# Fewer filler matmuls, rotary tables in an earlier transfer, and a query transpose copied in two halves

## What was changed

Two of four filler matmuls ahead of the mixing go. The cosine and sine columns move from the transfer `tables` to `latent_w`, and what is left of `tables` is issued behind the second half of the query weights. The transposes of tile 1's queries are split into two halves in two banks, with a semaphore and a ScalarE copy for each; the scores begin behind the first copy, and wait for the second at their middle.

```diff
-LATENT = {"wc": NP * P, "wk": F}
-TABLES = {"cos": D, "sin": D, "ident": P, "wv": F}
+LATENT = {"wc": NP * P, "wk": F, "cos": D, "sin": D}
+TABLES = {"ident": P, "wv": F}
...
+        def ps_tq_half(n): return bank(T - 1, (DD, A)[n])[:, 0:NC // 2 * P]
...
             sp.dma_start(wq_sb[:, 0:NP // 2, :], wq[:, 0:NP // 2, :]).then_inc(wq_in[0], 16)
+            sp.dma_start(wq_sb[:, NP // 2:NP, :], wq[:, NP // 2:NP, :]).then_inc(wq_in[1], 16)
             sp.dma_start(tables_sb[:, :], tables).then_inc(tables_in, 16)
-            sp.dma_start(wq_sb[:, NP // 2:NP, :], wq[:, NP // 2:NP, :]).then_inc(wq_in[1], 16)
...
-            def turn_sum(t, parts, rot, part_sin, acc, turned):
-
-                pe.wait_ge(parts, t + 1)
-                for c in range(NC):
-                    cols = slice(c * P, (c + 1) * P)
-                    pe.matmul(acc[:, cols], rot[:, t, cols], table("ident"), start=True, stop=False, is_transpose=True)
-                    mm = pe.matmul(acc[:, cols], part_sin[:, cols], table("ident"), start=False, stop=True, is_transpose=True)
-                mm.then_inc(turned, 1)
+            def turn_query_sum(n):
+
+                if n == 0:
+                    pe.wait_ge(q_parts, T)
+                else:
+                    pe.wait_ge(k_blk_ready, HH * T)
+                for c in range(NC // 2):
+                    rows = slice((NC // 2 * n + c) * P, (NC // 2 * n + c + 1) * P)
+                    acc = ps_tq_half(n)[:, c * P:(c + 1) * P]
+                    pe.matmul(acc, q_rot[:, 1, rows], table("ident"), start=True, stop=False, is_transpose=True)
+                    mm = pe.matmul(acc, q_sin[:, rows], table("ident"), start=False, stop=True, is_transpose=True)
+                mm.then_inc(q_halves_turned, 1)
...
                 pe.wait_ge(k_blk_ready, HH * (t + 1))
                 for c in range(NC):
+                    if t == 1 and c == NC // 2:
+                        pe.wait_ge(q_t_ready, 3)
                     for b in range(NB):
...
-            keep_clock(bank(0, A), 4)
+            keep_clock(bank(0, A), 2)
...
-            turn_sum(1, q_parts, q_rot, q_sin, ps_tq(1), q_turned)
+            turn_query_sum(0)
+            turn_query_sum(1)
             scores(1)
...
-            dve.wait_ge(tables_in, 16)
+            dve.wait_ge(latent_in, 16)
             rope_parts(0, k_mm, ps_k(0), k_rot, ps_k_sin(0), k_parts)
...
+            def query_half_copy(n):
+                act.wait_ge(q_halves_turned, n + 1)
+                act.activation(q_t[:, 1, NC // 2 * n:NC // 2 * (n + 1), :].rearrange("p c n -> p (c n)"), ps_tq_half(n),
+                               ACT.Copy).then_inc(q_t_ready, 1)
...
-            query_copy(1)
+            query_half_copy(0)
+            query_half_copy(1)
             prob_exp(0, 0)
```

More of the change, by code:

```diff
@@ L91, in table @@
         def table(name):
+            if name in LATENT:
+                return latent_sb[:, latent_cols[name]]
             return tables_sb[:, tables_cols[name]]
@@ L213, in build @@
         q_parts, k_parts, q_roped, k_roped = sem("q_parts"), sem("k_parts"), sem("q_roped"), sem("k_roped")
+        q_halves_turned = sem("q_halves_turned")
         q_turned, k_turned, q_t_ready = sem("q_turned"), sem("k_turned"), sem("q_t_ready")
@@ L839, in key_blocks, with query_copy @@
                                    scale=mixing_part("quarter")[:, e:e + 1]).then_inc(k_blk_ready, 1)
-            def query_copy(t):
-                act.wait_ge(q_turned, t + 1)
-                act.activation(q_t[:, t, :, :].rearrange("p c n -> p (c n)"), ps_tq(t), ACT.Copy).then_inc(q_t_ready, 1)
+            def query_copy():
+                act.wait_ge(q_turned, 1)
+                act.activation(q_t[:, 0, :, :].rearrange("p c n -> p (c n)"), ps_tq(0), ACT.Copy).then_inc(q_t_ready, 1)
+            def query_half_copy(n):
+                act.wait_ge(q_halves_turned, n + 1)
+                act.activation(q_t[:, 1, NC // 2 * n:NC // 2 * (n + 1), :].rearrange("p c n -> p (c n)"), ps_tq_half(n),
+                               ACT.Copy).then_inc(q_t_ready, 1)
             def prob_exp(t, half):
@@ L927, in _ @@
             wo_high(0)
-            query_copy(0)
+            query_copy()
             key_blocks(1, range(3, HH))
```

## What the kernel has to compute

```python
# x: (64, 32, 512); all float32
h   = gelu(cond @ W0 + b0); h = gelu(h @ W1 + b1)
att = softmax(h @ W2 + b2)                                  # (64, 8)
y   = einsum('boi,bih->boh', einsum('bk,koi->boi', att, weight), x) + (att @ bias_k)[:, :, None]
q   = rope((y @ Wq).reshape(64, 32, 32, 16))                # q*cos + rotate_half(q)*sin
k   = rope(((y @ Wc) @ Wk).reshape(64, 32, 32, 16))
v   = ((y @ Wc) @ Wv).reshape(64, 32, 32, 16)
x   = x + (softmax(q k^T / 4) v).reshape(64, 32, 512) @ Wo
z   = conv1d(x, groups=4, taps=9) + (cond @ c_weight.T)[:, :, None] + side
x   = x + z @ W.T + b + lora(z, A, Bm, softmax(z @ Wr.T))
```

## The kernel as it stood

| what | us |
|---|---|
| time, median of 3 runs (lowest, highest) | 58.54 (58.49, 58.66) |
| the profiled execution's own time | 59.04 |
| its span, slowest core (core 4) | 57.2 |
| spans of the eight cores | 55.7 to 57.2 |
| TensorE busy in the span | 51.9 (91%) |
| VectorE, ScalarE busy | 31.3, 29.7 |
| granted TensorE clock, core 4 | 1.000 |
| `x_in` load issued | 1.64 |
| first `mix_blk` of VectorE begins, takes | 8.39, 0.29 |
| ScalarE takes up the second half of `wq_sb`, having waited 0.64 for its load | 16.89 |
| VectorE begins tile 0's keys' cosine product in cores 0, 3, 5 (waits for tables: 0.24, none, none) | 14.63, 14.65, 14.07 |
| ScalarE copies tile 1's turned queries: begins, takes | 26.45, 0.60 |
| first `prob` exponential behind it | 26.94 |

### Its profile

How to read it: one execution, slowest core, us unless ns; L and a number is a source line. 1 busy time by engine, 2 the same in 40 slices (tenths; PEclk the granted TensorE clock), 3 DMA queues, 4 the chain that set the end, 5 groups by cost and what they waited for, 6 DMA issues and landing times.

```text
span 57.2 us, 1538 instructions; the slowest of 8 cores (55.7 to 57.2 us)
## 1 busy us (share of the span) xinstructions
PE 51.9 (91%) x639; PEld 39.5 (69%) x639; DVE 31.3 (55%) x72; ACT 29.7 (52%) x66; POOL 25.0 (44%) x26
## 2 busy tenths in 40 slices
PE   4999999999997999994989799999999999999910
PEld 1366834999454487683866566786798999999900
DVE  2001298295399694299599631858286332446530
ACT  1813930153959999987975890095512404243100
POOL 6924019993099994779450009019960000000000
PEclk9999999999999999999999999999999999999999
DMA  0693999989999999410440000000000000000252
GB/s 0 162 111 57 258 318 212 176 229 394 408 341 291 324 309 208 115 41 7 97 103 11 0 0 0 0 11 0 0 0 0 0 11 0 0 0 0 89 183 95
DMA packets 3431, 6.52 MB, mean 114 GB/s; under 512 B 382, under 2 KB 2430, under 8 KB 3168
## 3 DMA queue, kind: packets, MB, share of 16 engines
q1 hardware_dynamic: 2992, 6.09, 40.5%
q10 hardware_dynamic: 432, 0.33, 1.8%
HBM read 5.34 MB, written 0.52 MB: 103 GB/s over the span
## 4 chain that ended last, share of the span: by engine, by line
PE 55%; DMA 22%; DVE 9%; SPq 4%; ACT 3%; issue 3%
DMA tables_sb<-in_tables 22%; PE ps L473 10%; PE ps L400 4%; PE ps L450 4%; PE ps L439 4%; PE ps L445 4%; PE ps L494 4%; PE ps L489 4%; PE ps L483 4%; PE ps L328 3%; PE ps L387 3%; DVE prob L671 2%; DVE s_max L667 2%; PE ps L342 2%; PE ps L347 2%
## 5 line engine op out<-in xcount | busy, mean ns | idle before, releaser
L981 POOL TENSOR_TENSOR wf_lo<-wf_raw,wf_hi 128x548 fp32r<-128x548 f32 x4 | 5.4, 1366 | 7.7 <-ACT wf_hi L905 7.7
L985 POOL TENSOR_TENSOR wo_lo<-wo_raw,wo_hi 128x512 fp32r<-128x512 f32 x4 | 5.1, 1278 | 2.3 <-ACT wo_hi L909 2.3
L981 POOL TENSOR_TENSOR wq_lo<-wq_sb,wq_hi 128x512 fp32r<-128x512 f32 x4 | 5.0, 1275 | 2.4 <-ACT wq_hi L905 2.4
L473 PE MATMUL ps<-late_sb,x_ph 128*128 128x128 f32 x48 | 5.8, 277 | 0.0
L473 PEld LDWEIGHTS ps<-late_sb,x_ph 128*128 128x128 f32 x48 | 5.6, 192 | 0.3 <-issue 0.2
L270 PE MATMUL ps<-const-bfloat16-1.0 128*128 128x512 bf16 (+1 forms) x11 | 5.1, 609 | 0.8 <-PEq L1104 0.8
L838 ACT ACTIVATE k_blk<-ps,mixing_sb 128x512 f32<-128x512 f32 x8 | 4.9, 722 | 0.0
L328 PE MATMUL ps<-wq_sb,hid 128*128 128x512 f32 x8 | 3.8, 592 | 0.0
L1001 POOL MEMSET val_blk<- 128x4352 f32 x1 | 3.7, 3720 | 0.0
L270 PEld LDWEIGHTS ps<-const-bfloat16-1.0 128*128 128x128 bf16 x11 | 1.5, 141 | 2.8 <-issue 2.7
L667 DVE TENSOR_REDUCE s_max<-ps 128x16 f32<-128x512 f32 x4 | 2.7, 684 | 0.6 <-PE ps L400 0.6
(11 more groups left out here) (126 smaller groups left out, 122.3 us busy)
## 6 DMA issues: line engine op xcount, KB each, us to landing
wf_raw<-in_wf SPq DMA_DIRECT2D x1, 1096.0 KB, 18.5
wq_sb<-in_wq SPq DMA_DIRECT2D x2, 512.0 KB, 11.8
wo_raw<-in_wo SPq DMA_DIRECT2D x1, 1024.0 KB, 14.6
val_blk<-val SPq DMA_DIRECT2D x8, 68.0 KB, 3.4
x_in<-in_x_tok SPq DMA_DIRECT2D x1, 512.0 KB, 7.7
latent_sb<-in_latent_w SPq DMA_DIRECT2D x1, 512.0 KB, 8.6
tables_sb<-in_tables SPq DMA_DIRECT2D x1, 336.0 KB, 12.5
out<-q_rot SPq DMA_DIRECT2D x2, 128.0 KB, 1.8
```

Source lines behind the costliest of these rows:

```text
L473: mm = pe.matmul(ps_y(t)[:, b * P:(b + 1) * P], x1_ph[:, t, b, d:d + M], wconv[:, d, :], start=False, stop=(d == 2), skip_group_check=True)
L981: pool.tensor_tensor(lo[:, n, :], raw[:, n, :], hi[:, n, :].bitcast(f32), ALU.subtract).then_inc(lo_ready, 1)
L985: pool.tensor_tensor(wo_lo[:, c, :], wo_raw[:, c, :], wo_hi[:, c, :].bitcast(f32), ALU.subtract)\
```

## Measured

Faster: a run takes 1.5% less time than it did.

| | kernel before | changed kernel |
|---|---|---|
| time, median (lowest to highest), same chip | 58.53 (58.49 to 58.66) | 57.78 (57.46 to 58.72) |
| ratio of the two | 1 | 0.985, 95% interval 0.980 to 0.990 |
| profiled execution's own time | 59.04 | 57.70 |
| its span, slowest core | 57.2 (core 4) | 55.9 (core 0) |
| spans of the eight cores | 55.7 to 57.2 | 55.2 to 55.9 |

One of the four executions of the changed kernel, 58.72 us, fell in a slower state and is not in the ratio; without it the median is 57.70. The spans differ by 1.3 us, more than the times do: the profiled execution of before took 59.04 us, half a microsecond above its own median, so its slowest core is not typical. Stretches are therefore compared core by core.

What follows compares the result with a forecast made beforehand. TensorE was taken as the bound from the mixing on, its queue nearly closed; fillers 0.15, tables 0.2 and halves 0.5 sum to 0.85 us, giving 57.7 us, with a range of 57.25 to 58.25.

Steps and rivals of the forecast that it cites:

- The halves: Ahead of tile 1's scores: copying one half during the other's transposes closes most of TensorE's 0.73 us gap; gains 0.5 us.
- the cap: At tile 1's scores: VectorE waited 0.58 us for them and is busy before, so the gain is limited near 0.5 us.
- The fillers: Ahead of the mixing: two fewer free TensorE 0.85 us earlier, but x_in lands at 9.35, so only 0.15 to 0.2 us.
- The tables: Keys' rotation: earlier cosines and sines end its wait; values wait up to 0.3 us for late weights; net gain 0.2 us.
- The way to the other side: Mixing and latent stages: idle TensorE's clock falls, costing 2 to 3 us, about 60.2 us; slower by over 0.3%: 0.07.

## Looking back

### Why the prediction came out right, and where a step of it missed

The change made the kernel faster mainly because tile 1's scores no longer wait for one whole copy of the turned queries: with the split alone the kernel took 62.04 us against 62.87 for the kernel before on the same chip, a ratio of 0.987 where the whole change has 0.985 on two other chips. The prediction was 57.7 us; the medians are 57.78 and 57.77.

**The halves, predicted 0.5 us: right mechanism, slightly low.** The argument was that TensorE idled 0.73 us ahead of tile 1's scores, that VectorE waited 0.58 of that, and that the gain is capped there. From tile 0's scores to the output projection all cores went from 9.93 to 10.01 us down to 9.32 to 9.34, so 0.60 to 0.68 us, and VectorE's wait is gone: the cap was a little low, not the argument. It comes in two parts. With the split kept, but the scores started only behind both copies, the same stretch took 9.72 us and the kernel 58.21 us instead of 57.77. So about 0.2 us come from copying the first half while the second is turned, and about 0.4 us from starting the scores behind the first half. Behind the projection nothing took it back: projection to convolution stayed at 7.7 us. Ahead of the projection something can: in a second profile of the changed kernel the slowest core waited 0.40 us for the loads of the value blocks `val_blk`, which tile 1's attention now takes up 7.68 us behind the start of tile 1's values instead of 8.28 to 8.35, and kept about half of the gain; the other fifteen cores of the two profiles did not wait.

**The fillers, predicted 0.15 to 0.2 us because the mixing would wait for x_in: right in size, wrong in reason.** The landing at 9.34 us was that of core 4 before; on the other seven cores of that profile x_in landed at 7.4 to 9.0 us, and in the changed kernel it landed at 7.35 us on core 0, well before the mixing at 8.77. Even on core 4 the reading gives nothing to gain: its mixing began 0.18 us behind the landing, and on core 6, which stood idle until x_in came, the same distance was 0.17. That the size fits is luck. What holds the mixing otherwise is the weight block, which VectorE begins at about 8.1 and needs 0.3 for, and, in some cores, fillers that run slowly and end late. The timelines of two cores of the kernel before show both kinds. Core 1:

```profile
core 1 of [0, 1, 2, 3, 4, 5, 6, 7], span 56.7 us
...
6.64 1.06 PE L295 MATMUL ps<-ctx_prod,ones 128*128 128x256 f32 x2
7.50 1.91 PE L270 MATMUL ps<-const-bfloat16-1.0 128*128 128x512 bf16 x4
9.20 0.64 PE L303 MATMUL ps<-mix_blk,x_in 128*128 128x128 f32 x2
```

Core 7:

```profile
core 7 of [0, 1, 2, 3, 4, 5, 6, 7], span 55.7 us
...
6.02 0.60 PE L295 MATMUL ps<-ctx_prod,ones 128*128 128x256 f32 x2
6.45 1.03 PE L270 MATMUL ps<-const-bfloat16-1.0 128*128 128x512 bf16 x4
8.20 0.71 PE L303 MATMUL ps<-mix_blk,x_in 128*128 128x128 f32 x4 [0.72 <-DVE mix_blk L616]
```

The same four fillers took 1.91 us on one core and 1.03 on the other. On core 7 they end before the weights are ready and cost nothing. On core 1 the mixing begins 0.8 us after its weights were ready at 8.41, although x_in had landed at 7.7: the stretch from mixing weights to latent is 3.72 us instead of 2.95. Cutting two fillers helps only cores of the slow kind (those where four fillers last longer than 1.03 us, or two longer than 0.60), and gives a part back on them, as the mixing then begins before TensorE is at its full rate. Core 3 of the changed kernel:

```profile
core 3 of [0, 1, 2, 3, 4, 5, 6, 7], span 55.6 us
...
7.49 1.06 PE L274 MATMUL ps<-const-bfloat16-1.0 128*128 128x512 bf16 x2
8.46 1.22 PE L307 MATMUL ps<-mix_blk,x_in 128*128 128x128 f32 x4
9.47 0.49 PE L317 MATMUL ps<-bias_blk,even_share 128*128 128x128 f32 x2
9.80 1.06 PE L307 MATMUL ps<-mix_blk,x_in 128*128 128x128 f32 x8
```

The first four mixing records take 1.22 us where core 7 of the kernel before needed 0.71, the next eight run at the usual rate. Over the cores of the slow kind the stretch had a mean of 3.42 us before (six cores of one profile) and 3.19 after (ten cores of two profiles): 0.2 us. What sets the time is the worst core, and there the record has more: the longest stretch of an execution was 3.68 to 3.75 us in all three profiles with four fillers, and 3.26 to 3.48 in all four with two. The times agree. On one chip the split alone, with four fillers, took 61.87 to 62.34 us, and with two fillers 61.66 to 61.82 in four of five executions and 62.64 in the fifth: 0.3 us by the medians, though the two ratios to the kernel before, 0.987 and 0.982, have intervals that overlap.

**The tables, predicted 0.2 us net from the cosines' and sines' earlier transfer, with a wait of up to 0.3 us at the values: this step missed.** The prediction had the rest of the tables landing near 16.9 us. The wait did not come: from latent to values every core of two profiles took 4.83 to 4.86 us, as before, with the tables landed at 14.25 on core 0 and the values at 16.51. The gain did not come either: the 0.36 us were those of one core in one execution, and the other seven cores of the same profile had 0.60 us between values and transposes, as after the change. With the tables put back in their old transfer and place the kernel had a ratio of 0.982, and with the split alone 0.987, with the split and the tables' move 0.988: the move is worth nothing that shows. The term had been read from the slowest core of a profile that took 59.04 us, 0.5 above the median.

**The way to the other side, a fall of TensorE's clock for want of fillers, about 60.2 us with two fewer, given as a risk.** It is real, but lies one step further and is smaller than the 2 to 3 us counted. With no filler at all the mixing records took 421 ns at the median instead of 275, seven of eight cores lost 1.1 to 1.8 us before the latent stage, and the kernel took 62.99 us where two fillers gave 61.75 on the same chip. On two of the seven the granted clock fell to 0.50 during the idle time ahead of the mixing; the other five had run slowly already and did not speed up. With two fillers up to 0.5 us of it shows, in cores that had run slowly before as well. The Trainium skill, "TensorE: Matmul & The Clock Gate", section "What's actually happening", says that the throttled state (1.2 GHz) is the default and that activity releases it, at a point that varies from run to run; the fillers at the same place of the same program agree with that, with records of 634 ns on core 1 and 379 on core 7, while the granted clock reads 1.00 in both.

The sum came out nearly exact because the halves brought 0.1 more, the tables 0.2 less than said; that the errors cancel is luck. What is open: how much of the 0.75 to 0.88 us is the fillers' own (0.15 to 0.3 us by what the halves leave over and by the pair of runs), and how often the wait for the value blocks falls on the slowest core.

### What to carry to other kernels

Where a PSUM result is produced, copied by another engine and consumed by the first, split it so that the first part is copied while the second is made and the consumer starts on the first part; count the gain up to the next engine's wait, and check on every core that it is still there several stages on, as a load that used to be in time may now be late. A filler that keeps TensorE at its rate should end just as its successor's operands are ready: compare its end with that time on all cores, since the same fillers last almost twice as long on some. A term read from the slowest core alone should be looked up on the other cores before it enters a sum.

### What the runs showed of the hardware

- The same 128x512 fillers take 634 ns a record on some cores and 379 on others of one execution (two more of them add 0.85 or 0.43 us, by 1.91 against 1.06 and 1.03 against 0.60), and the records of a 128x128 mixing matmul 421 or 275 ns, while the granted clock in the profile is 1.00 in both. The slow records are those of the lower level: without fillers two cores whose records also took 421 ns read 0.50 for them. Which kind a core is changes from execution to execution: core 1 was slow before, fast in the first profile of the changed kernel and slow in the second.
- One chip held the granted clock at 0.81 from 17 to 19 us on, and took 62.87 us for the kernel that took 58.53 and 58.59 us elsewhere; on it the halves alone brought 1.3%. The cores went down in pairs and not by the die: in the profile with four fillers cores 2 and 3 had a mean of 0.87 and the other six 1.00, and without fillers cores 0, 1, 6 and 7 had 0.84 to 0.87 and the others 0.97 to 1.00.
- A copy of 128x512 fp32 from PSUM took 0.60 us on ScalarE, two of 128x256 took 0.82 together: splitting costs 0.2 us of ScalarE, which it had to spare here.
